# A post-norm attention and FFN block: the join of the next tokens' halves placed among POOL's loads, low parts formed by POOL, and one key projection of the last batch moved

### Which function is being tuned?

```python
x = layernorm(x + attention(x))        # x: (4, 512, 512), 16 heads of 32, causal, qkv and out projections with bias
g = x @ ((gate_w - 128) * gate_scale).T      # gate_w, up_w: (2048, 512) int32
u = x @ ((up_w - 128) * up_scale).T
h = silu(g) * u
x = layernorm(x + h @ ((down_w - 128) * down_scale).T)   # down_w: (512, 2048) int32
```

### Which lines change?

`join(B + 1)` moves from behind the 48 loads to a place ahead of load 16. It now writes into `z_tok`, from which ACT and DVE take the high and low parts of the second FFN batch (`y_whole`); the load of the residual into `z_tok` therefore waits for those low parts, and DVE's `finish` begins two steps later in each FFN batch. In attention the low parts of batches 2 to 4 are formed by POOL in place of DVE, and ACT's high parts move to other steps. In the last batch the keys of the last two groups are projected at the beginning of the next group, with `join(B)` after them, and the addition of the bias to the last residual moves to the last group.

```diff
--- before.py
+++ after.py
@@ -64,8 +64,9 @@
     PRODUCT_STEPS = [8, 8, STEPS, STEPS, STEPS, STEPS]
     INVERSE_STEP = 15
     SLOTS = 7
-    X_STEPS = [1, 2, 5, 6]
+    X_STEPS = [1, 2, 3, 4]
     X_FIRST = [3, 5, 6, 7]
+    X_LAST = [6, 7, 9, 11]
 
 
     W_TILES = [(kind, n) for n in range(2) for kind in "qk"] + [("v", t) for t in range(NT)] + [
@@ -100,6 +101,12 @@
             return [("q", 2), ("k", 2), ("q", 3)], [8, 0, 0, 4, 0, 4, 8, 3, 0, 3, 2, 0, 0, 4, 0, 0]
         if G == 2:
             return [("k", 3)] + ahead, [8, 4, 0, 0, 0, 0, 0, 0, 6, 0, 6, 0, 6, 0, 0, 6]
+        if G == GROUPS - 4:
+            return [("v", b, QH), ("v", b, QH + 1), ("q", G + 2)], [6, 0, 0, 3, 0, 3, 6, 0, 4, 0, 5, 0, 5, 0, 0, 4]
+        if G == GROUPS - 3:
+            return [("k", G + 1), ("o", b - 1, 0), ("o", b - 1, 1), ("q", G + 2)], EVEN
+        if G == GROUPS - 2:
+            return [("k", G + 1), ("o", b - 1, QH), ("o", b - 1, QH + 1)], EVEN[:11] + [0] * 5
         if g == 0:
             return [("v", b, QH), ("v", b, QH + 1)] + ahead, EVEN
         if g == 1:
@@ -107,7 +114,7 @@
         if g == 3:
             return ([("v", b + 1, 0), ("v", b + 1, 1)] + ahead, EVEN) if b < LAST else ([], [0] * STEPS)
         before = [("o", b - 1, t) for t in range(QH, NT)]
-        return (before + ahead, AMONG_X) if b < LAST else (before, AMONG_X[:8] + [0] * (STEPS - 8))
+        return before + ahead, AMONG_X
 
     def tasks_at(s):
         return [i for i in range(BLOCKS) if TASK_STEPS[i] == s]
@@ -116,7 +123,8 @@
         return [m for m in range(len(PRODUCTS)) if PRODUCT_STEPS[m] == s]
 
     def x_at(G, s):
-        return [c for c in range(ND) if (X_STEPS if G > NG else X_FIRST)[c] == s] if G % NG == 2 else []
+        steps = X_FIRST if G < NG else X_STEPS if G < GROUPS - NG else X_LAST
+        return [c for c in range(ND) if steps[c] == s] if G % NG == 2 else []
 
     FILLING = [filling(G) for G in range(GROUPS)]
 
@@ -224,6 +232,8 @@
 
     SHORT_PIECES = FIRST_PIECES + [p for i in range(NI) for p in pieces_at(i, True)]
     INTS = 2
+
+    JOIN_AT = 16
     HIDS = NT
 
 
@@ -466,6 +476,9 @@
             wait_full(eng, "t", G, i)
             copy(probsT[:, (G * BLOCKS + i) % SLOTS, :], bank_of("t", G, i)[:, :]).then_inc(drained_of("t", G, i), 1)
 
+        def y_whole(b):
+            return z_tok if isinstance(b, int) and b == 0 else yT_next
+
         def residual(b):
             return scan_buf if b == LAST else z_tok
 
@@ -603,8 +616,7 @@
                 sp.wait_ge(*piece_evicted(("d", 0, t), SHORT_PIECES))
             load_short(3)
             store_y1(B - 1)
-            sp.wait_ge(third_stored, 16 * NT)
-            sp.wait_ge(y1_stored, 16 * (B - 1) * NT)
+            sp.wait_ge(yT_done, ND)
             sp.dma_start(z_tok[:, :, :], y1_v[0]).then_inc(r_loaded, 16)
 
             def store_out(b):
@@ -668,9 +680,12 @@
                 if n <= B:
                     wait_full(pool, "k", NG * n - 1)
                     out = x_whole
+                elif n == B + 1:
+                    pool.wait_ge(y1_stored, 16 * NT * LAST)
+                    out = z_tok
                 else:
                     out = yT_next
-                    if n == B + 1:
+                    if n == B + 2:
 
                         for kind in range(3):
                             pool.wait_ge(staged[kind][2], 16 * ND)
@@ -679,6 +694,11 @@
                 for c in range(ND):
                     nc.gpsimd.tensor_copy(out[:, c, :].bitcast(U16).rearrange("p (s h) -> p s h", h=2),
                                           halves[:, c, :, :].rearrange("p h s -> p s h")).then_inc(joined, 1)
+
+            def next_lo(n, c):
+                pool.wait_ge(x_hi_done, NT + ND * (n - 1) + c + 1)
+                nc.gpsimd.tensor_tensor(xT_lo[:, c, :], x_whole[:, c, :], xT_hi[:, c, :].bitcast(F32),
+                                        ALU.subtract).then_inc(xT_done, 1)
 
             def widen_inverse(G):
 
@@ -719,13 +739,22 @@
 
             for G in range(GROUPS):
                 b, g = divmod(G, NG)
-                if g == 2:
+                if g == 2 and b < LAST:
                     join(b + 1)
+                    if b > 0:
+                        next_lo(b + 1, 0)
+                        next_lo(b + 1, 1)
                 if G > 0:
                     att_lo(G - 1)
                 if g == 2 and b == LAST:
+                    join(B)
+                    next_lo(B, 0)
+                    next_lo(B, 1)
+                if g == 2 and b > 0:
+                    next_lo(b + 1, 2)
+                    next_lo(b + 1, 3)
+                if G == GROUPS - 1:
                     add_bias(LAST)
-                if G == GROUPS - 1:
                     store_third()
                     choose_path()
                 widen_inverse(G)
@@ -743,6 +772,8 @@
             for j in range(HG):
                 pool.wait_ge(score_full[j], GROUPS * PER_GROUP)
             for m in range(len(PIECES)):
+                if m == JOIN_AT:
+                    join(B + 1)
                 if m >= INTS:
 
                     pool.wait_ge(*piece_evicted(PIECES[m - INTS]))
@@ -750,7 +781,6 @@
                 kind, n = PIECES[m][:2]
                 src = gate_v[n] if kind == "g" else up_v[n] if kind == "u" else down_v[n, PIECES[m][2]]
                 nc.gpsimd.dma_start(w_int[:, m % INTS, :], src).then_inc(fw_loaded[m % INTS], 16)
-            join(B + 1)
             for b in range(B - 1):
                 root(b, var2_done, rstd2_done)
                 if b + 2 < B:
@@ -906,7 +936,7 @@
                 if c == 0:
                     act.wait_ge(up_full, (b + 1) * NI)
                 act.wait_ge(joined, b * ND + (ND * B + c + 1))
-                nc.scalar.activation(xT_hi[:, c, :], yT_next[:, c, :], ACT.Copy).then_inc(yT_hi_done, 1)
+                nc.scalar.activation(xT_hi[:, c, :], y_whole(b)[:, c, :], ACT.Copy).then_inc(yT_hi_done, 1)
 
             def first_batch(weights):
                 for n in range(len(FIRST_PIECES)):
@@ -1095,14 +1125,14 @@
                         inverse_sum(G, 0)
                     if s == 9:
                         inverse_sum(G, 1)
-                    for c in x_at(G, s):
-                        next_lo(b + 1, c)
+                    for c in x_at(G, s) if b == 0 else ():
+                        next_lo(1, c)
                     if (G, s) in W_STEPS:
                         w_lo(W_STEPS[G, s])
                     for job in ENDED.get(G * STEPS + s, []):
                         if job[0] == "o":
                             output_statistics(*job[1:])
-                    if g == 2 and s == 9 and b > 0:
+                    if g == 2 and s == (12 if b == LAST else 9) and b > 0:
                         variance(b - 1, mv_done, var_done)
             normalise(GROUPS - 1)
 
@@ -1124,7 +1154,7 @@
             def y_lo(b):
                 for c in range(ND):
                     dve.wait_ge(yT_hi_done, b * ND + c + 1)
-                    nc.vector.tensor_tensor(xT_lo[:, c, :], yT_next[:, c, :], xT_hi[:, c, :].bitcast(F32),
+                    nc.vector.tensor_tensor(xT_lo[:, c, :], y_whole(b)[:, c, :], xT_hi[:, c, :].bitcast(F32),
                                             ALU.subtract).then_inc(yT_done, 1)
 
             def drain_down(b, t):
@@ -1162,7 +1192,8 @@
                 steps = finish(b - 1)
                 for i in range(NI):
                     hidden(b, i, up_acc[i % 2])
-                    next(steps, None)
+                    if i >= 2:
+                        next(steps, None)
                 if ahead:
                     y_lo(b)
                     for t in range(NT):
```

### Where does the old version spend its time?

How to read it: one execution, slowest core, us unless ns; L and a number is a source line. 1 busy time by engine, 2 the same in 40 slices (tenths; PEclk the granted TensorE clock), 3 DMA queues, 4 the chain that set the end, 5 groups by cost and what they waited for, 6 DMA issues and landing times.

```text
span 768.6 us, 11736 instructions
## 1 busy us (share of the span) xinstructions
PE 715.2 (93%) x4368; PEld 554.5 (72%) x4368; DVE 398.3 (52%) x1004; ACT 374.6 (49%) x900; POOL 167.9 (22%) x182
## 2 busy tenths in 40 slices
PE   7998899999999999997999993299999999999995
PEld 6776577776777777775888882188888888888884
DVE  4766766776666866678433220353326432463335
ACT  3665776676666866677565540122223222322230
POOL 0000312226132440338262223300010002000003
PEclk9999999999999999999999997599999999999998
DMA  8701654246733483324979745430340013000201
GB/s 309 199 14 29 138 139 136 70 110 157 242 84 67 99 245 112 84 78 102 226 152 202 241 141 150 115 90 28 136 105 6 0 45 119 0 1 28 82 1 56
DMA packets 97207, 83.35 MB, mean 108 GB/s; under 512 B 64128, under 2 KB 73344, under 8 KB 97024
## 3 DMA queue, kind: packets, MB, share of 16 engines
q1 hardware_dynamic: 90624, 62.69, 28.5%
q0 software_dynamic: 6528, 19.93, 11.3%
HBM read 59.53 MB, written 22.02 MB: 106 GB/s over the span
## 4 chain that ended last, share of the span: by engine, by line
PE 84%; DVE 6%; DMA 4%; ACT 3%; issue 1%; POOL 1%; SPq 0%; POOLq 0%; DVEq 0%; ACTq 0%
PE bank L1451 15%; PE bank L1452 15%; PE bank L1244 11%; PE bank L1323 9%; PE bank L1459 7%; PE bank L1458 7%; PE bank L1262 6%; PE bank L1306 5%; PE bank L1344 5%; PE bank L1281 4%; DVE probs L1002 2%; ACT probs L795 2%; DMA w_int<-in_L_ffn_up_w_dram 2%; DMA w_int<-in_L_ffn_down_w_dram 1%; DVE xT_lo L981 1%
## 5 line engine op out<-in xcount | busy, mean ns | idle before, releaser
L795 ACT ACTIVATE probs<-probs,neg_max 128x128 f32<-128x128 f32 (+3 forms) x256 | 140.4, 552 | 6.9 <-DVE neg_max L1002 6.9
L1002 DVE CUSTOM_DVE_ANT_0 probs<-bank,causal 128x128 f32<-128x128 f32 (+3 forms) x256 | 111.7, 483 | 40.2 <-PE bank L1306 40.2
L1118 DVE SCALAR_TENSOR_TENSOR hid<-bank,u_scale,silu 128x512 f32<-128x512 f32 x64 | 48.0, 750 | 160.7 <-PE bank L1452 159.6
L1451 PE MATMUL bank<-xT_hi,gateT 128*128 128x512 f32 x256 | 100.7, 393 | 27.5 <-DVE xT_lo L1127 27.5
L1452 PE MATMUL bank<-xT_lo,gateT 128*128 128x512 f32 x256 | 100.5, 393 | 0.0
L1323 PEld LDWEIGHTS bank<-ident,probs 128*128 128x128 f32 x640 | 71.2, 140 | 40.5 <-issue 25.7
L1451 PE MATMUL bank<-xT_hi,upT 128*128 128x512 f32 x256 | 100.1, 391 | 0.0
L1452 PE MATMUL bank<-xT_lo,upT 128*128 128x512 f32 x256 | 100.1, 391 | 0.0
L1323 PE MATMUL bank<-ident,probs 128*128 128x128 f32 x640 | 88.3, 277 | 6.7 <-DVE probsT L467 5.3
L847 ACT ACTIVATE probsT<-bank 128x512 f32<-128x512 f32 x80 | 47.7, 597 | 96.0 <-PE bank L1323 94.5
L896 ACT ACTIVATE silu<-bank,g_scale 128x512 f32<-128x512 f32 x64 | 44.0, 687 | 103.5 <-PE bank L1452 103.5
(11 more groups left out here) (102 smaller groups left out, 1156.7 us busy)
## 6 DMA issues: line engine op xcount, KB each, us to landing
halves<-x_tok SPq DMA_DIRECT2D x7, 1024.0 KB, 6.7
x_tok<-halves SPq DMA_DIRECT2D x7, 1024.0 KB, 7.9
scan_buf<-in_L_ffn_gate_w_dram SPq DMA_DIRECT2D x4, 1024.0 KB, 5.3
scan_buf<-in_L_ffn_up_w_dram SPq DMA_DIRECT2D x4, 1024.0 KB, 5.6
scan_buf<-in_L_ffn_down_w_dram SPq DMA_DIRECT2D x4, 1024.0 KB, 5.0
w_int<-in_L_ffn_gate_w_dram POOLq DMA_DIRECT2D x16, 256.0 KB, 3.0
w_int<-in_L_ffn_up_w_dram POOLq DMA_DIRECT2D x16, 256.0 KB, 2.9
w_int<-in_L_ffn_down_w_dram POOLq DMA_DIRECT2D x16, 256.0 KB, 3.6
```

The costliest lines, as they stand in the source:

```text
L795: nc.scalar.activation(probs[qb][:, j, :], probs[qb][:, j, :], ACT.Exp, bias=neg_max[:, qb, j:j + 1], scale=-1.0, accum_out=row_sum[:, qb, ...
L1002: nc.vector.tensor_tensor_reduce(out=probs[qb][:, j, :], in0=score[j][:, first:first + w], in1=causal[:, S - w:S], scale=-SCALE, scalar=-F ...
L1118: nc.vector.scalar_tensor_tensor(out=hid[:, i % 2, :], in0=bank[:, :], scalar=u_scale[:, i:i + 1], in1=silu[:, i % 2, :], op0=ALU.mult, op ...
L1451: nc.tensor.matmul(acc[n][:, :], w[:, c, cols], form(xT_hi[:, c, :]), start=c == 0, stop=False)
```

### How long did it take before?

| | us |
|---|---|
| median of 3 runs | 775.86 (772.34 to 777.63) |
| the profiled execution | 770.71 |
| its span in the trace | 768.6 |
| PE busy in the span | 715.2 (93%) |
| DVE, ACT, POOL busy | 398.3, 374.6, 167.9 |
| PE busy in 350 to 362 (last attention groups) | 7.89 of 12 |
| PE busy in 440 to 470 (end of the first FFN batch) | 27.24 of 30 |
| PE busy in 470 to 500 | 4.79 of 30 |
| PE busy in 620 to 700 (a later FFN batch) | 80.00 of 80, 354 matmuls |

### What was expected?

PE was taken to bound nearly the whole span, with one large hole between the FFN batches. 775.86 - 29 (hole and half clock) + 1 (attention) = 748 us; predicted 747.5 us, between 741 and 753.

### What happened to the run time?

The kernel now needs 3.8% less time.

| | before | after |
|---|---|---|
| median, us | 774.18 (772.34 to 777.63, 4 runs) | 744.45 (743.29 to 748.34, 4 runs) |
| ratio | | 0.962 (95% interval 0.9567 to 0.9673) |
| the profiled execution, us | 770.71 | 743.29 |
| its span, us | 768.6 | 741.4 |
| PE busy, us | 715.2 (93%) | 713.6 (96%) |

The kernel is faster by 29.7 us in the medians and by 27.2 us between the two profiled executions. (The one of before was a low one, 770.71 beside a median of 774.18, so its difference is the smaller one.)

What follows compares the result with a forecast made beforehand.

Steps and rivals of the forecast that it cites:

- the hole with the clock behind it: Between first and second FFN batch: PE's 27.5 us wait closes, plus 2.4 us of half clock, less 1: 29 us.
- gave 1 us back: Between the FFN batches: the hole closes but for perhaps 1 us, taken off 27.5 + 2.4.
- The join can run early: POOL's join ahead of load 16 runs 432.3 to 436.8, 31 us before PE ends the first batch.
- POOL's loads end near 496: POOL's queue: the loads remaining after the moved join start 5.6 us later and end near 496.
- The root is asked for 11 us after the loads: Second FFN batch, POOL: root asked for near 507.5, two steps of 5.4 us later, 11 us after the loads.
- the strongest way to slower: Delayed loads take 7 us a pair, root near 550, DVE and PE stand 42 us: 790 us; slower by over 1%: 0.02.
- Attention costs 1 us: Attention: 2 us perhaps regained, about 3 us perhaps lost in a PE stall; net cost 1 us.
- 2 us back: Attention: filling group 14 may take back 2 us of the 4.1 us of holes in 350 to 362.
- a stall of 3 us: Last attention group: bias addition (5.90 us on POOL) ahead of widening the inverse (1.38 us slack) may stall PE about 3 us.
- POOL's low parts at nothing: Elsewhere in attention: the low parts moved to POOL fit its idle time.

### Why the prediction held in its sum, and where its parts missed

The main cause of the measured 29.7 us (774.18 to 744.45) is the place of the second FFN batch's join in POOL's queue. Before the change it stood behind 48 loads, and PE stood 27.5 us for the low parts that hang on it. With the join alone moved, the kernel took 742.25 us (ratio 0.959). With the join alone put back it took 770.82 us (ratio 0.996). With the join ahead of load 40 instead of load 16, the second batch began at 481.5 instead of 470.6 us and the span grew by 12.5 us.

The forecast was 747.5 us. The term that carries it, the hole with the clock behind it, was right in cause and size. That the rest of the sum fitted too is in part luck: in attention a gain and a loss were both two to three times the forecast ones and cancelled, the loads overran by 7 us without reaching anything, and a wait of 1.9 us was not foreseen at all.

- **The hole and the clock behind it: right.** The prediction counted 27.5 us for the hole and 2.4 us for the half clock after it, and gave 1 us back. The trace after has no such wait and a full clock there, so nothing was given back. In the profiled pair: 27.45 + 2.4 gained, 0.8 lost in attention and 1.9 lost in a new wait in the first FFN batch, together 27.15 us; the spans differ by 27.2. The 0.8 us is within what two traces of the same attention differ by (see below).
- **The join can run early: right, 2.6 us late.** The prediction put it at 432.3 and it ran at 434.89 us, still 33 us before ACT read its result (467.72). The stores that it waits for were issued 4.9 us later than before (429.48 instead of 424.60), because they stand in SP's queue behind the late row of the last point below. The text of the kernel gives a reason for writing into `z_tok`: the old target shares its memory with staged weights of the first batch. No run tried the early join with the old target.
- **POOL's loads end near 496: wrong, though harmless.** The last was issued at 503.12. The prediction moved them by 5.6 us, for the join alone, and that came near up to the load issued at 471.79 us, 5.2 us later than before. Then the DMA transposes for the next tokens, which wait for the join and the low parts, ran at 471.5 to 483.5, in the middle of the loads, and by 492.63 us the loads had fallen 8.4 us further behind. Between 470 and 500 the DMA engines were busy 0.86 of the time, 0.43 before, and POOL's idle time between two loads grew to 4.8 us at the worst. With the join alone moved the loads fell behind in the same place, from 5.2 to 13.4 us; no run took the transposes away.
- **The root is asked for 11 us after the loads: 3.9 us.** It was asked for at 507.57 (the prediction said 507.5), but POOL had been free for 3.9 us only. DVE did not wait for it: the root ended at 508.61, and DVE first used it a step later, at 512.76. So the strongest way to slower that the prediction named, late loads that hold up the root, had about 8 us of room. Without the two steps of 5.4 us by which `finish` begins later, by an estimate from these rows, POOL would have come free 7 us after the root was asked for, and DVE would have stood about 3 us. No run tried that.
- **Attention costs 1 us: the sum near, its terms too small.** The prediction expected 2 us back and a stall of 3 us. By the fourth step of the last group the score matmuls were 5.2 us ahead (352.68 instead of 357.92). Of this lead 2.5 us were there at 290 us already, where the prediction had put POOL's low parts at nothing: two waits of PE for transposed probabilities, 0.79 us each, were gone there, and the two groups that held them were 1.3 us shorter each. The rest came in the groups after that (numbers 12 to 14), where the projections are placed anew (in 320 to 360 us PE's waits for transposed probabilities fell from two of 2.8 us together to one of 0.9). The last group gave it all back: 1.2 us for the low part of the attention output, 2.8 us for the widened inverse, which stood behind the bias addition (4.99 us on POOL, as foreseen), and 1.6 us of half clock behind that. Attention ended 0.8 us later in this trace. In two more traces with this attention, those with the join ahead of load 40 and behind all loads, the wait of 2.8 us came back without half clock behind it. From the first score matmul to the first matmul of the FFN these two took 362.9 and 363.2 us, the kernel after the change 364.2, and the attention of before 363.5 and 365.3 us in its two traces. So it is not shown that attention itself became longer or shorter.
- **What the prediction left out: 1.9 us in the first FFN batch.** The last join of attention was put behind the last keys, and ended 3.2 us later. SP's queue waits for that join before its next transposes, and everything that it issues afterwards, scales and staged weights too, came 3 us later. ACT, with PE behind it, waited for one of them. The wait is in all three traces that differ only in the join's place (1.94 us with the change as made, 3.83 with the join ahead of load 40, 3.16 with it behind all loads) and in neither of the two with the attention of before. From its first matmul to its end the first FFN batch took 90.1, 95.2 and 93.5 us in the three, the latter two with half clock behind the wait, and 88.0 and 87.8 us in the two.

The chain of that last point, by the timeline of SP in the kernel before and, below it, of SP, ACT and PE in the one after:

```profile
340.43 10.27 SPq L519 DMA_TRANSPOSE x_tok<-y_scratch  x8
387.44 5.17 SPq L559 DMA_TRANSPOSE stage<-down_short  x4
```

```profile
343.64 10.53 SPq L532 DMA_TRANSPOSE x_tok<-y_scratch  x8
390.71 6.18 SPq L572 DMA_TRANSPOSE stage<-down_short  x4
399.79 1.33 ACT L896 ACTIVATE downT<-stage,minus_zero 128x512 fp32r<-128x512 bf16 x2 [3.70 <-DMA stage<-down_short]
402.60 0.50 PE L1482 MATMUL bank<-xT_hi,gateT 128*128 128x512 f32 x1 [1.94 <-DVE hid L1148]
```

The stage came 3.3 us later (387.44 to 390.71), ACT stood 3.70 us for it, DVE behind ACT, and PE 1.94 us behind DVE. With the join alone moved and attention as before, this wait is absent and the median is 742.25 us, 2.2 us below that of the whole change. The intervals of the two ratios overlap (0.9562 to 0.9621 and 0.9567 to 0.9673), so with the early join the times show no gain from the attention half, and do not prove a cost, though the slowest of the four runs without it (743.13) is below the fastest of the four with it (743.29). What the traces do show of a cost is the first FFN batch, 2.1 us longer in the profiled pair.

With the bias addition behind the widening of the inverse, attention ended about 4.6 us earlier (counted from the last group) and the kernel took 745.7 us, no less than with the change as made (744.45). The time won was spent in waits for the same row of SP's transfers, 2.99 and 2.53 us, and in half clock behind them. In that run SP's row, and not POOL, bound PE in the first FFN steps. That the row itself could be shortened was not tried.

That POOL can take the low parts at all without a wait of PE in the middle batches is seen in the waits: between 20 and 320 us PE waited no more than before, and reached the end of group 11 2.5 us earlier (287.7 instead of 290.2 us). One low part took 1.28 us on POOL where DVE needed 0.68. The Trainium skill's page "Trainium Architecture — The Big Picture", section "The five engines, in one table", has POOL at half DVE's speed in streaming elementwise work. The trace agrees with that (a factor of 1.9).

### To carry to other kernels

An engine's queue is a place in time. A piece of work that a later stage waits for must not stand behind issues whose results nobody needs yet, and its target must be a buffer that is free at that earlier time. Before moving work from one engine to another to fill small holes, follow who waits for it across the queues: here a join 3.2 us later delayed a whole row of SP's transfers and cost PE 1.9 us, 60 us further on. When a stretch is bound by such a row of transfers, time won ahead of it is not won.

### What was not expected of the hardware?

After 27.45 us of idle time PE ran at half clock for 5.5 us (matmuls 0.43 us apart). In the run with the bias moved it also did so after idle times of 2.99 and 2.53 us, for about 3 us each: the granted clock was 0.83 both in 386 to 396 and in 402 to 412 us of that run, 1.00 in the same windows of the kernel after the change, where PE had stood 1.94 us. So a short wait may cost as much again in clock. It does not always: behind the wait of 2.8 us for the widened inverse the kernel after the change lost 1.6 us at half clock (granted 0.83 in 366 to 376 us), and the kernels with the join ahead of load 40 and behind all loads, with the same wait in the same place, ran on at 1.00. What decides it is open. The Trainium skill's page "TensorE: Matmul & The Clock Gate", Part 1, states that this gate has two levels, 1.2 and 2.4 GHz; the granted clocks of 0.50 and 1.00 and the spacings of 0.43 and 0.23 us agree with it.
